# Moving the turn and the down projection of the hidden activations one slot later, on TensorE and ScalarE

## The chip, the cores and the metric

The kernel runs on one core of a Trainium2 chip. The metric is the device time of one execution, in microseconds (us), as the median over several executions. The profile is of one execution.

## What is computed

Input x has 4 sequences of 1024 tokens with 128 features. The block is a selective state-space layer, a layer norm, a gated feed-forward layer whose operands are quantised to FP4 in blocks of 16 and back, and a second layer norm:

```python
u  = silu(conv3(x))                          # 3 taps over time
B, C = split(u @ W_bc + b_bc)                # 16 states each
dt = softplus((u @ W_dt + b_dt) @ W_dtp + b_dtp)
h[t] = exp(A * dt[t]) * h[t-1] + B[t] * x[t] * dt[t]
y  = sum_n C[t, n] * h[t, :, n] + x * Dcoeff
x1 = layernorm(x + y)
g  = silu(fp4(x1) @ fp4(w_gate).T) * (fp4(x1) @ fp4(w_up).T)      # 352 wide
out = layernorm(x1 + fp4(g) @ fp4(w_down).T)
```

## The kernel before

The 4096 tokens are cut into eight units of 512 (two per sequence). A step handles five units at once, each at another stage: `a` is the next unit (transposed input, convolution, u, dt, C), `s` the one whose scan runs, `f` the one before it (residual, x1, quantisation of x1, gate and up products), `g` and `h` the two before that (quantisation of the hidden activations; then their down projection and the output norm). Step i has s = unit i. A unit `h` exists in steps 3 to 7; `a` exists in steps 0 to 6. In step 3 unit 3 is scanned, in which the scan goes on from unit 2's last state.

Each step has 16 slots, one for each scan (group k of states and channels). Every engine runs one program through them; its order is written out by hand. The table `AT` says in which slot an operation stands, and inside a slot the order is that of the calls in `step`. An engine takes its instructions in that order: one that waits on a semaphore holds up all behind it.

The parts that matter here, by the tile they write:

- VectorE: `db` (L913, B times dt times x, one per 4 slots), the 16 scans (`states`, L929), `u_feat` (slot 4, L947), `dtx` (L940), the quantisation of x1 (from slot 7, L852 `qx_amax`) and the gate tiles (`hidden`, L982 and L987, slot 15 and slots 0 to 2 of the next step).
- GpSimd: eight `product` pairs (L677, one per odd slot), the four operations that finish `xq` (L706, L693, L698, L717), those that finish `hq` (L723, L693, L698, L736), and the two layer norms' `rstd` (L685 and L687): the one for x1 in slot 4, the one for the output in slot 8. It waits there for ScalarE's variance of the output (`act variance`, slot 8).
- ScalarE: one `ps_decay` per slot, two slots ahead of the scan (L460); `r_feat` (L557), the three copies of the turned hidden activations (`hq_t`, L582), `tanh_c` (L522), two softplus activations with a table load on either side (L529, L530), `x1` (L563, slot 6; printed as `x`), the two variances (L544), `c_rep` (L536, slots 8 to 11), `y_out` (L595, slot 11).
- TensorE: the convolution's taps (L1173), the sums over states (L1149, L1152, into `ps_y`), B spread over partitions (L1193, `ps_b`), the residual (L1203), the turns of `hq` (L1247: three chunks of 128, 128 and 96 columns through one PSUM bank, `ps_f2`, each waiting until ScalarE has copied the last), z (L1179, the input of dt), the down projection (L1231 and L1233), C spread over partitions (L1186, `ps_prep`).

The down projection waits for the third copy, and C0 stands behind it on TensorE. `hq_t` chunk j is copied in slot `act hq` + j, and turned in slot `pe hq` + j; the four tiles of the down projection stand in two halves, in the slots `pe down`. In one slot TensorE first does B (`spread_b`), then the sums (`sum_states`), then these calls; ScalarE first does its decay, then `gate(f)`, `down` and `prep`:

```python
if g is not None:
    gate(g, k + GROUPS)
if f is not None:
    gate(f, k)
if h is not None:
    down(h, k, ps_f2, (hidden_done, g.at(TILES, TILES)))
if a is not None:
    prep(a, 1 - p, k)
```

Of the kernel before, what the change touches and what calls it, by code (L numbers as in the profile page):

```python
# [73 lines left out]

AT = {
    "pe x": 0, "pe conv": (1, 2), "pe z": 4, "pe B": (11, 15, 3, 7), "pe C": (7, 8, 9, 10),
    "pe sum": (7, 11, 15, 2), "pe r": 3, "pe xq": 13, "pe tiles": 14, "pe hq": 2, "pe down": (5, 6),
    "act x": 1, "act tanh": 3, "act dt": 5, "act C": (8, 9, 10, 11),
    "act r": 3, "act r variance": 4, "act x1": 6, "act xq": 13, "act tiles": 14, "act hq": 3,
    "act variance": 8, "act y": 11,  # L80
    "dve u": 4, "dve dtx": 6, "dve tiles": 15,
    "dve x quant": {0: (7, False), 1: (7, False), 2: (8, True), 4: (10, True), 5: (10, False)},
# [1278 lines left out]
```

## Time and profile before

| | |
|---|---|
| median of 3 executions | 389.62 us |
| lowest and highest | 388.86 and 394.41 us |
| the profiled execution | 388.86 us |
| span in its trace | 387.1 us |
| mean granted TensorE clock | 0.899 of full |

The span runs from the first instruction to the last; 1.8 us of the execution lie around it. In the trace, step 3 begins with the scan at 128.82 us, step 4 at 169.82, step 5 at 209.66, step 6 at 250.97 and step 7 at 290.85. An "x4" in a row of the trace is a run of four like instructions merged; an fp32 product shows as two matmuls.

### The profile page before, as it was taken

How to read it: one execution, taken by the hardware profiler on the slowest of the kernel's cores; microseconds unless marked ns; L12 is line 12 of the kernel's file. 1: busy time of each engine (PE TensorE's matmuls, PEld its weight loads, DVE VectorE, ACT ScalarE, POOL GpSimd, SP SyncE). 2: the span in 40 equal slices, each digit the busy share in tenths (PEclk: the TensorE clock that was granted, in tenths of full speed). 3: DMA queues.
4: the chain of work that ended last, by engine and by line, in shares of the span. 5: the costliest groups of instructions: out<-in, count | busy, mean ns of one | idle time of the engine just before them, and what ended most of it. 6: DMA issues, size and time to landing. Idle time of an engine off the chain costs nothing.

```text
span 387.1 us, 3984 instructions
## 1 busy us (share of the span) xinstructions
PE 267.1 (69%) x1130; PEld 124.3 (32%) x1130; DVE 328.6 (85%) x378; ACT 215.6 (56%) x490; POOL 292.6 (76%) x171
## 2 busy tenths in 40 slices
PE   2557759668766869588867887678768571774783
PEld 1123213113212335144512362236232441243373
DVE  4776979999999988989898999999897997537870
ACT  3354836864666459545964496547853553132234
POOL 0083647677498999799879987998989798947542
PEclk9968999699969999989998999899979895887798
DMA  3740550370046004700272009200820000000001
GB/s 64 160 111 2 122 124 0 68 176 0 2 96 151 1 0 90 166 16 2 50 168 54 2 8 206 58 3 1 176 68 2 0 0 28 0 3 1 27 2 54
DMA packets 19246, 21.86 MB, mean 56 GB/s; under 512 B 6096, under 2 KB 15128, under 8 KB 19224
## 3 DMA queue, kind: packets, MB, share of 16 engines
q1 hardware_dynamic: 18504, 21.05, 24.0%
q10 hardware_dynamic: 720, 0.56, 0.8%
q8 instruction: 9, 0.15, 0.1%
q14 instruction: 13, 0.11, 0.1%
HBM read 2.72 MB, written 2.10 MB: 12 GB/s over the span
## 4 chain that ended last, share of the span: by engine, by line
PE 27%; DVE 24%; ACT 15%; POOL 14%; issue 12%; SPq 4%; DMA 2%; POOLq 0%; DVEq 0%; ACTq 0%
DVE states L929 9%; DVE db L913 8%; PE ps_b L1193 4%; PE ps_f L1218 3%; ACT ps_decay L460 3%; SPq L417 3%; PE ps_prep L1173 3%; PE ps_f L1226 2%; POOL product L677 2%; PE ps_y L1152 2%; POOL xq L717 2%; DVE hidden L982 2%; POOL qx_norm L693 2%; POOL qx_norm L698 2%; DMA dt_rep<-dtx 2%
## 5 line engine op out<-in xcount | busy, mean ns | idle before, releaser
L677 POOL TENSOR_TENSOR product<-states,c_rep 128x1024 f32<-128x1024 f32 x64 | 151.7, 2375 | 30.8 <-DVE states L929 29.9
L460 ACT ACTIVATE ps_decay<-dt_rep,aneg 128x512 f32<-128x512 f32 x128 | 87.9, 694 | 57.0 <-DVE states L929 53.9
L929 DVE TENSOR_TENSOR_SCAN states<-ps_decay,states,db 128x512 f32<-128x512 f32 x64 | 79.2, 1259 | 2.9 <-POOL product L677 2.9
L913 DVE SCALAR_TENSOR_TENSOR db<-ps_b,bbc_rep,dt_rep 128x2048 f32<-128x2048 f32 x31 | 72.3, 2331 | 6.0 <-PE ps_b L1193 3.9
L929 DVE TENSOR_TENSOR_SCAN states<-ps_decay,db 128x512 f32<-128x512 f32 x64 | 75.5, 1202 | 0.2
L1193 PE MATMUL ps_b<-u_feat,wbc_rep 128*128 128x512 f32 x64 | 41.0, 728 | 15.5 <-DVE db L913 15.5
L1186 PE MATMUL ps_prep<-u_feat,wbc_rep 128*128 128x512 f32 x56 | 31.6, 645 | 15.9 <-ACT c_rep L536 15.8
L1218 PE MATMUL ps_f<-gate_t,xq_t 128*128 128x352 f32 x64 | 31.6, 580 | 13.4 <-DVE hidden L982 7.9
L1152 PE MATMUL ps_y<-product,gather 128*32 128x512 f32 x256 | 38.0, 669 | 3.7 <-POOL product L677 3.7
L574 ACT ACTIVATE gate_tanh<-ps_f 128x352 f32<-128x352 f32 x32 | 14.8, 464 | 45.0 <-PE ps_f L1218 45.0
L1226 PE MATMUL ps_f<-up_t,xq_t 128*128 128x352 f32 x64 | 29.0, 540 | 0.7 <-ACT y_out L595 0.7
L536 ACT ACTIVATE c_rep<-ps_prep,bbc_rep 128x512 f32<-128x512 f32 x28 | 19.5, 695 | 16.1 <-PE ps_prep L1186 16.0
L982 DVE SCALAR_TENSOR_TENSOR hidden<-gate_tanh,ps_f 128x352 f32<-128x352 f32 x32 | 16.1, 502 | 14.3 <-ACT gate_tanh L574 14.3
L1210 PE MATMUL ps_f<-ident,xq 128*128 128x128 f32 x32 | 6.4, 335 | 27.3 <-POOL xq L717 27.3
L1173 PE MATMUL ps_prep<-x_feat,tap_diag 128*128 128x512 f32 x42 | 21.3, 615 | 4.2 <-ACT x_feat L516 4.2
L1193 PEld LDWEIGHTS ps_b<-u_feat,wbc_rep 128*128 128x128 f32 x64 | 13.3, 225 | 30.0 <-DVE db L913 20.3
L1186 PEld LDWEIGHTS ps_prep<-u_feat,wbc_rep 128*128 128x128 f32 x56 | 8.4, 188 | 40.2 <-ACT c_rep L536 32.7
L1218 PEld LDWEIGHTS ps_f<-gate_t,xq_t 128*128 128x128 f32 x64 | 10.9, 211 | 31.8 <-DVE hidden L982 17.3
L1247 PE MATMUL ps_f<-ident,hq 128*128 128x128 f32 (+1 forms) x60 | 9.8, 289 | 13.5 <-ACT hq_t L582 6.4
L687 POOL TENSOR_TENSOR rstd<-var_eps,power 128x4 f32<-128x4 f32 x16 | 17.9, 1119 | 1.3
L736 POOL TENSOR_TENSOR hq<-qh_norm,qh_scale 128x1408 f32<-128x1408 f32 x7 | 18.1, 2591 | 0.9 <-DVE qh_norm L877 0.9
L987 DVE TENSOR_TENSOR hidden<-hidden,ps_f 128x352 f32<-128x352 f32 x32 | 16.7, 521 | 1.9 <-PE ps_f L1226 0.7
(169 smaller groups left out, 502.6 us busy)
## 6 DMA issues: line engine op xcount, KB each, us to landing
dt_rep<-dtx SPq DMA_DIRECT2D x124, 128.0 KB, 2.4
x_tok<-in_L_attn_x SPq DMA_DIRECT2D x8, 256.0 KB, 3.0
out<-y_out SPq DMA_DIRECT2D x8, 256.0 KB, 2.3
dt_rep<-dtx ACTq DMA_DIRECT2D x4, 128.0 KB, 3.7
hidden<-in_L_ffn_w_down SPq DMA_DIRECT2D x1, 176.0 KB, 3.3
x_feat<-in_L_attn_x SPq DMA_DIRECT2D x8, 0.5 KB, 2.6
hidden<-in_L_ffn_w_gate SPq DMA_DIRECT2D x1, 128.0 KB, 2.8
hidden<-in_L_ffn_w_up SPq DMA_DIRECT2D x1, 128.0 KB, 2.6
```

The costliest lines, as they stand in the source:

```text
L460: nc.scalar.activation(ps_decay[BANK_OF[k]][:], dt_rep[p][:, c, 0, :], ACT.Exp, scale=aneg[:, c, m:m + 1]).then_inc(decay_done, 1)
L536: nc.scalar.activation(c_rep[o][:, m, :], ps_prep[:], ACT.Identity, bias=bbc_rep[:, 1, m:m + 1]).then_inc(prep_evac, 1)
L677: nc.gpsimd.tensor_tensor(product[:, j % PRODUCTS], states[p][:, first:first + 2, :], over(c_rep[p][:, j // SET_PAIRS, :], 2), ALU.mult).t ...
L913: nc.vector.scalar_tensor_tensor(out=db[m % DB][:], in0=over(ps_b[:], QUADS), scalar=bbc_rep[:, 0, m:m + 1], in1=dt_rep[p][:, :, 1, :], op ...
L929: nc.vector.tensor_tensor_scan(out=states[p][:, k % ring, :], data0=ps_decay[BANK_OF[k]][:], data1=db[k // QUADS % DB][:, k % QUADS, :], i ...
L982: nc.vector.scalar_tensor_tensor(out=hidden[:, i, :], in0=gate_tanh[:, i % 2, :], scalar=1.0, in1=ps_f1[:, 0:INNER], op0=ALU.add, op1=ALU. ...
L1152: last = nc.tensor.matmul(ps_y[c * E:(c + 1) * E, :], gather[:], product[:, (m * SET_PAIRS + c // 2) % PRODUCTS, c % 2, :], start=False, s ...
L1173: last = nc.tensor.matmul(ps_prep[:], tap_diag[:, tap], x_feat[o][:, tap:tap + UNIT], start=(tap == 0), stop=(tap == 2))
L1186: nc.tensor.matmul(ps_prep[:], wbc_rep[:, 1, m], u_feat[o][:], start=True, stop=True)\
L1193: nc.tensor.matmul(ps_b[:], wbc_rep[:, 0, m], u_feat[o][:], start=True, stop=True).then_inc(b_mm, 1)
L1218: nc.tensor.matmul(ps_f1[:, 0:INNER], xq_t[:, i * 128:(i + 1) * 128], gate_t[:], start=True, stop=True).then_inc(gate_mm, 1)
L1226: nc.tensor.matmul(ps_f2[:, 0:INNER], xq_t[:, i * 128:(i + 1) * 128], up_t[:], start=True, stop=True).then_inc(up_mm, 1)
```

## The change

The three turns of `hq` move from TensorE's slots 2 to 4 to slots 3 to 5, their copies on ScalarE from slots 3 to 5 to slots 4 to 6, and the two halves of the down projection from slots 5 and 6 to 6 and 7. Nothing is added or taken away. In the last part of the program (after step 7) the calls are written out, and their order stays.

```diff
-    "pe sum": (7, 11, 15, 2), "pe r": 3, "pe xq": 13, "pe tiles": 14, "pe hq": 2, "pe down": (5, 6),
+    "pe sum": (7, 11, 15, 2), "pe r": 3, "pe xq": 13, "pe tiles": 14, "pe hq": 3, "pe down": (6, 7),
...
-    "act r": 3, "act r variance": 4, "act x1": 6, "act xq": 13, "act tiles": 14, "act hq": 3,
+    "act r": 3, "act r variance": 4, "act x1": 6, "act xq": 13, "act tiles": 14, "act hq": 4,
```

TensorE in slots 2 to 5 of step 3, before (`ps_f<-ident,hq` is a turn, `x3` repeats the row for the other tiles):

```order
L1247 MATMUL ps_f<-ident,hq 128x128 [waits hidden_done,hq_done]
L1247 MATMUL ps_f<-ident,hq 128x128 x3
L1173 MATMUL ps_prep<-x_feat,tap_diag 128x512 x2
L1193 MATMUL ps_b<-u_feat,wbc_rep 128x512 [waits db_done]
L1203 MATMUL ps_f<-center,r_feat 128x128 [waits silu_done,res_done]
L1203 MATMUL ps_f<-center,r_feat 128x128 x3
L1247 MATMUL ps_f<-ident,hq 128x128 [waits hq_evac]
L1247 MATMUL ps_f<-ident,hq 128x128 x3
L1247 MATMUL ps_f<-ident,hq 96x128 [waits hq_evac]
L1247 MATMUL ps_f<-ident,hq 96x128 x3
L1179 MATMUL ps_prep<-u_feat,wz 128x512 [waits u_done]
```

The same place after:

```order
L1173 MATMUL ps_prep<-x_feat,tap_diag 128x512 x2
L1193 MATMUL ps_b<-u_feat,wbc_rep 128x512 [waits db_done]
L1203 MATMUL ps_f<-center,r_feat 128x128 [waits silu_done,res_done]
L1203 MATMUL ps_f<-center,r_feat 128x128 x3
L1247 MATMUL ps_f<-ident,hq 128x128 [waits hidden_done,hq_done]
L1247 MATMUL ps_f<-ident,hq 128x128 x3
L1247 MATMUL ps_f<-ident,hq 128x128 [waits hq_evac]
L1247 MATMUL ps_f<-ident,hq 128x128 x3
L1179 MATMUL ps_prep<-u_feat,wz 128x512 [waits u_done]
L1247 MATMUL ps_f<-ident,hq 96x128 [waits hq_evac]
L1247 MATMUL ps_f<-ident,hq 96x128 x3
```

The first turn has moved behind the taps, B and the residual, and the third behind z.

ScalarE in slots 5 and 6 of step 3, after:

```order
L460 ACTIVATE ps_decay<-dt_rep,aneg 128x512 [waits scan_done]
L582 ACTIVATE hq_t<-ps_f 128x512 [waits down_mm]
L529 ACT_TABLE_LOAD [waits dt_in1,dt_in2,dt_in0,dt_in3,dtx_done]
L529 ACTIVATE dtx<-ps_prep,bz 128x512 [waits prep_mm]
L530 ACTIVATE ps_prep<-ps_prep,bz 128x512
L460 ACT_TABLE_LOAD
L460 ACTIVATE ps_decay<-dt_rep,aneg 128x512 [waits scan_done]
L563 ACTIVATE x_2<-ps_f,rstd 128x128 [waits rstd_done0]
L563 ACTIVATE x_2<-ps_f,rstd 128x128 x3
L582 ACTIVATE hq_t<-ps_f 96x512 [waits down_mm]
```

The third copy (96x512) stood before the first of the two table loads; it now stands behind both, the softplus pair, a decay and x1.

TensorE in slots 6 and 7 of step 3, after:

```order
L1231 MATMUL ps_f<-x_0,ident 128x128 [waits hq_evac]
L1233 MATMUL ps_f<-down_t,hq_t 128x128 x3
L1231 MATMUL ps_f<-x_0,ident 128x128
L1233 MATMUL ps_f<-down_t,hq_t 128x128 x3
L1193 MATMUL ps_b<-u_feat,wbc_rep 128x512 [waits db_done]
L1149 MATMUL ps_y<-x_feat,skip_diag 32x512 [waits product_done,res_done]
L1149 MATMUL ps_y<-x_feat,skip_diag 32x512 x3
L1152 MATMUL ps_y<-product,gather 32x512 x4
L1231 MATMUL ps_f<-x_0,ident 128x128
L1233 MATMUL ps_f<-down_t,hq_t 128x128 x3
L1231 MATMUL ps_f<-x_0,ident 128x128
L1233 MATMUL ps_f<-down_t,hq_t 128x128 x3
```

All four tiles stood ahead of B; now two stand behind the sums, directly ahead of C0.

## Rows read from the trace of the kernel before

**Rows 1.** The page, part 1: busy time of each engine.

```profile
PE 267.1 (69%) x1130; PEld 124.3 (32%) x1130; DVE 328.6 (85%) x378; ACT 215.6 (56%) x490; POOL 292.6 (76%) x171
```

**Rows 2.** VectorE's instructions grouped by line, 128 to 296 us; last column: idle before.

```profile
L982 DVE SCALAR_TENSOR_TENSOR hidden<-gate_tanh,ps_f 128x352 f32<-128x352 f32 x18 | 9.0, 499 | 5.2 <-ACT gate_tanh L574 5.2
...
L947 DVE SCALAR_TENSOR_TENSOR u_feat<-tanh_c,ps_prep 128x512 f32<-128x512 f32 x4 | 2.8, 688 | 1.7 <-ACT tanh_c L522 1.7
L852 DVE TENSOR_REDUCE qx_amax<-x 128x32 f32<-128x512 f32 x4 | 2.7, 687 | 4.1 <-ACT x L563 4.1
```

**Rows 3.** TensorE in order of time, step 3: start, length (us), idle before in brackets.

```profile
138.88 0.66 PE L1247 MATMUL ps_f<-ident,hq 128*128 128x128 f32 x4 [1.48 <-POOL hq L736]
139.38 1.88 PE L1173 MATMUL ps_prep<-x_feat,tap_diag 128*128 128x512 f32 x4
...
146.07 0.47 PE L1231 MATMUL ps_f<-x,ident 128*128 128x128 f32 x2
...
149.73 1.02 PE L1193 MATMUL ps_b<-u_feat,wbc_rep 128*128 128x512 f32 x2
...
152.53 1.13 PE L1186 MATMUL ps_prep<-u_feat,wbc_rep 128*128 128x512 f32 x2
154.49 1.13 PE L1186 MATMUL ps_prep<-u_feat,wbc_rep 128*128 128x512 f32 x2 [0.83 <-ACT c_rep L536]
...
164.27 0.63 PE L1210 MATMUL ps_f<-ident,xq 128*128 128x128 f32 x4 [2.99 <-POOL xq L717]
```

**Rows 4.** ScalarE in order of time, step 3.

```profile
144.06 0.61 ACT L582 ACTIVATE hq_t<-ps_f 128x512 f32<-128x512 f32 x1
...
145.41 0.59 ACT L582 ACTIVATE hq_t<-ps_f 96x512 f32<-96x512 f32 x1
...
150.49 1.12 ACT L563 ACTIVATE x<-ps_f,rstd 128x128 f32<-128x128 f32 x4
```

**Rows 5.** GpSimd in order of time, step 3.

```profile
154.13 0.86 POOL L685 TENSOR_TENSOR var_eps<-var,eps 128x4 f32<-128x4 f32 x1
...
156.21 2.55 POOL L677 TENSOR_TENSOR product<-states,c_rep 128x1024 f32<-128x1024 f32 x1
160.59 1.16 POOL L693 TENSOR_TENSOR qx_norm<-qx_norm,qx_magic 128x512 f32<-128x512 f32 x1 [1.83 <-DVE qx_magic L873]
...
164.08 2.36 POOL L677 TENSOR_TENSOR product<-states,c_rep 128x1024 f32<-128x1024 f32 x1
```

**Rows 6.** VectorE in order of time, ends of steps 3 and 4.

```profile
163.98 2.32 DVE L913 SCALAR_TENSOR_TENSOR db<-ps_b,bbc_rep,dt_rep 128x2048 f32<-128x2048 f32 x1
166.48 2.46 DVE L929 TENSOR_TENSOR_SCAN states<-ps_decay,states,db 128x512 f32<-128x512 f32 x2 [0.18 <-POOL product L677]
...
204.22 2.32 DVE L913 SCALAR_TENSOR_TENSOR db<-ps_b,bbc_rep,dt_rep 128x2048 f32<-128x2048 f32 x1
```

**Rows 7.** ScalarE in order of time, step 4.

```profile
186.05 0.59 ACT L582 ACTIVATE hq_t<-ps_f 96x512 f32<-96x512 f32 x1
```

**Rows 8.** TensorE in order of time, steps 1 and 2.

```profile
56.19 1.97 PE L1193 MATMUL ps_b<-u_feat,wbc_rep 128*128 128x512 f32 x2 [4.66 <-DVE db L913]
...
59.88 0.66 PE L1164 MATMUL ps_prep<-ident,x_tok 128*128 128x128 f32 x4
...
71.28 2.08 PE L1193 MATMUL ps_b<-u_feat,wbc_rep 128*128 128x512 f32 x2 [3.41 <-DVE db L913]
...
76.86 1.12 PE L1186 MATMUL ps_prep<-u_feat,wbc_rep 128*128 128x512 f32 x2
```

**Rows 9.** Step 2's stretch: engines' busy us, then PEclk (granted clock), DMA share, GB/s.

```profile
71.00:77.00 6.00, 5.72 (x19) 1.24 (x20) 5.71 (x9) 4.55 (x9) 3.62 (x3) 0.52 0.45 98
```

**Rows 10.** ScalarE in order of time, step 7.

```profile
309.65 1.11 ACT L563 ACTIVATE x<-ps_f,rstd 128x128 f32<-128x128 f32 x4
```

**Rows 11.** GpSimd in order of time, step 7.

```profile
317.54 0.19 POOL L685 TENSOR_TENSOR var_eps<-var,eps 128x4 f32<-128x4 f32 x1
...
323.19 1.15 POOL L693 TENSOR_TENSOR qx_norm<-qx_norm,qx_magic 128x512 f32<-128x512 f32 x1 [1.74 <-DVE qx_magic L873]
```

## The prediction

> **What bounds the kernel now.** I read the page's busy times first: VectorE works 85% of the span and GpSimd 76% [rows 1]. Then I took VectorE by line over the four full steps that have all five units (steps 3 to 6, 128 to 296 us). It idles 11 us there, nearly all of it before three lines: 5.2 us before the gate tiles, 1.7 before u (for ScalarE's tanh) and 4.1 before the quantisation of x1 (for ScalarE's x1) [rows 2]. So VectorE sets the pace, and waits some 2.7 us in a step of 40. TensorE and ScalarE are not busy enough to bound anything; what counts is when their results come. Therefore the change has to be worked out as a new timetable of one step, and I follow it to the place where VectorE or GpSimd next waits.
>
> **What the change gives.** In step 3 TensorE stood 1.48 us waiting for `hq` before the first turn, and the turn took it 0.50 more before the taps could start, at 139.38 [rows 3]. The taps now start at 137.40, 1.98 us earlier. B, the residual product and, on ScalarE, tanh follow them, all 1.98 earlier, so VectorE's wait for tanh ahead of u can go. The variance of the residual ended where the second copy began, at 144.06 [rows 4], now at 142.08. The first copy of `hq` goes in there. The second follows as the third followed the second before, 1.35 us later, at 143.43; z lies beside that. From the last copy ahead of the table load to x1 it was 5.08 us (145.41 to 150.49), mostly two table loads and the softplus pair [rows 4]. So x1 begins at 148.51, 2.0 us earlier, and VectorE's wait for it goes too. The gain in the first half of a step is at most these two waits, 1.7 + 4.1 over four steps [rows 2], some 1.5 us a step.
>
> **What the change costs.** The third copy stands behind x1 now. x1 takes 1.0, so the copy begins at 149.51 where it began at 145.41. The down projection started 0.66 after it (146.07) [rows 3], and starts now at 150.17. TensorE does its last turn right after the second copy, which ends at 144.0, and needs 0.7 for it, so it stands idle for some 5.4 us. Then: two tiles (half of 149.73 - 146.07 = 3.66, so 1.83), B and the sums (149.73 to 152.53, 2.80), two tiles (1.83). C0 starts at 156.63 instead of 152.53, 4.1 us late [rows 3]. Two things hang on it.
>
> The first is GpSimd. The variance of the output waits for the whole down projection, and takes 1.0: it ends at 157.65. GpSimd's norm of the output was at 154.13 [rows 5] and waits now, with three queues behind it: the product pair (156.21, now about 158.95), xq and all that follows. GpSimd had 1.83 us of slack before the xq codes [rows 5]. It is used up: the pair ends at 161.3, and from the codes' start to the next pair it is 3.49, so that pair starts at 164.8 instead of 164.08, 0.7 us late. In odd steps VectorE's last two scans wait for just this pair, as the ring of states holds four [rows 6]. So step 3 ends 0.7 us late, whatever VectorE gained in between.
>
> The second is C. C0 to C3 come 1.96 us apart, each waiting for ScalarE's copy of the last [rows 3], and the next unit's B waits behind C3. With C0 at 156.63 C3 is at 162.4, B at 163.3 to 164.4, and db at 164.4 instead of 163.98 [rows 6]: less than the 0.7 of GpSimd. In even steps it is this that decides. In step 4 the last copy was at 186.05 [rows 7]. The first turn had waited less there (1.0 us), and the second copy has to wait for a decay and this for scan 4, so the second copy now begins at 184.9 by my timetable, 1.15 before the last one of before. x1 is then 5.08 later at 190.0, the third copy at 191.0, C0 7.12 later (the same distance as in step 3, 145.41 to 152.53) at 198.1, B at 204.8, and db at 205.8 instead of 204.22 [rows 6]: 1.6 us late.
>
> **The clock.** In the trace, waits of TensorE of 3.4 and 4.7 us were followed by slow work. After 3.41 us idle, B, the sums and the way to C0 took 5.58 us (71.28 to 76.86), where step 3 needs 2.80 for the same: 2.8 us lost. After 4.66 us idle, B and one group of sums took 3.69 (56.19 to 59.88), about two thirds of the 2.80 at full clock: 1.8 lost [rows 8]. The granted clock in the first of these was 0.52, the lower level, 1.2 GHz [rows 9]. The new wait of 5.4 us lies directly ahead of the down projection, and C0 is at the end of it. I bound the loss by these two, 1.8 and 2.8 us, and take the middle, 2.3, for each step. I work from start to start here, as the starts of one engine add up. The Trainium skill's "TensorE: Matmul & The Clock Gate", section "HAM oscillation", tells of a kernel that waited before every tile and restarted each at the low clock, and prices it as half of the time spent at it. By that the 71 to 77 us stretch, 5.6 us long, would be 2.8; the sum would be 2 us larger than mine.
>
> The late group also does something good. Before, TensorE idled 2.99 us ahead of the turn of xq [rows 3] and ran slowly after it, and this is what VectorE waited for at a gate tile once a step, the 5.2 us of [rows 2]. Now C3, B and sums fill that gap: xq comes at 164.8 or later, and TensorE is busy to about 165. I take these waits as gone.
>
> **The sum.** Steps 3 and 5: 0.7 + 2.3 = 3.0 us each. Steps 4 and 6: 1.6 + 2.3 = 3.9 each. Together 13.8, less the 5.2 of the gate tiles: 8.6. Step 7 has no unit a, so no z, softplus, table loads or C. x1 was at 309.65 [rows 10]. The third copy is now behind it at 310.65, the down projection at 311.3, complete 6.46 later at 317.8, the variance at 318.8; GpSimd's norm was at 317.54 and had 1.74 us of slack after its product pair [rows 11], so the 1.3 us are hidden. Cost 0. Steps 0 to 2 have no unit h, and the last part keeps its order: 0. So 8.6 us on the 388.86 of the profiled execution, which is 0.8 below the median: 397.5 us. SyncE's queue has one store per step that waits for `y_out`, ahead of the next x; y gets 2 to 5 us later, and the next x is not turned before slot 0 of the following step, so I take it as hidden. The replication of dt and x*dt starts a good 1 us earlier and was not waited for in these steps.
>
> **Rivals.** (a) The clock stays up, or drops without effect: 8.6 less 4 x 2.3 gives 388.3, no change. For it: some of the work at the new place might run before the clock falls. Against it: both long waits in [rows 8] had their price. (b) Faster: the late down projection is hidden, GpSimd's slack is larger than I think, and the step keeps the gains. Then the waits of 1.7 + 4.1 go, and the 5.2 at the gate tiles perhaps: 383.1 down to 377.9. It needs C0's 4.1 us of delay not to reach db or the pair; it decides at GpSimd's wait of 1.83 [rows 5], which is smaller than the 2.7 by which its pair comes late. (c) Heavier: the waits at the gate tiles stay, since the xq chain itself is later by what GpSimd is (0.7 to 3 us): 397.5 + 5.2 = 402.7. (d) Slower on the main path by my account but with the loss at its upper bound: 4 x 0.5 more, 399.5; with the lower bound 395.5.
>
> **How the numbers follow.** The forecast with its bounds (394 to 400) 0.60; (a) 0.18; (b) 0.08; (c) 0.14. The range goes from just under (a) to (c): 387.5 to 402.5. A change of 2%, 7.8 us, is about what a measurement can tell here: slower than 397.4 is half of the forecast's chance and all of (c), 0.43; faster than 381.8 is most of (b), 0.05; the rest is 0.52. My forecast lies on that line.
>
> **What would show it.** In the trace after: tanh and u right behind the last operations before them, x1 about 2 us earlier relative to the step's first scan; TensorE idle for about 5 us before L1231, released by ScalarE's `hq_t`; the granted clock low in the down projection; GpSimd waiting 3 to 7 us at L685 for L544; VectorE waiting for C's side: at decays 11 to 13, at db (L913 from `ps_b`) or at scan 14 for L677; no wait at the gate tiles. It would be wrong if the third copy came before x1 in time by some slack that I don't see, if the clock stays at full, or if VectorE's gains carry over into the next step instead of being lost in its wait for db and the pair.

## The result

| | before | after |
|---|---|---|
| median | 392.01 us (4 executions beside the changed kernel) | 403.81 us (403.14 to 405.36, 4 executions) |
| ratio after/before | | 1.0323, interval 1.0274 to 1.0372 |
| the profiled execution | 388.86 us, clock 0.899 | 403.82 us, clock 0.877 |

The change makes the kernel 3.2% slower, by some 12 us. I had forecast 397.5 us, 7.9 above the 389.62 that were then the median, within 387.5 to 402.5. The direction is right; the size is not, and the measured time lies outside the range. Medians are over all executions, ratios leave out those that are over 1.5% above the fastest of their kernel.

The span of the profiled execution grew by 14.9 us, from 387.1 to 402.0. Reading the start of the first scan of each step tells where. "Rest" is from the start of step 7 to the end, and steps 0 to 2 are everything before step 3:

| us | steps 0-2 | step 3 | 4 | 5 | 6 | rest |
|---|---|---|---|---|---|---|
| before | 128.8 | 41.00 | 39.84 | 41.31 | 39.88 | 96.2 |
| after | 129.8 | 44.81 | 43.31 | 45.24 | 43.41 | 95.5 |

So 14.7 us are in the four full steps (162.0 before, 176.8 after). The 0.9 in steps 0 to 2 is hardly an effect of the change, which does not touch them: over the profiled executions of all kernels here step 0 takes 36.4 to 40.3 us, step 1 some 33.0 or 34.4 and step 2 37.4 or 38.2. So the four full steps are the better ruler below, beside the medians.

### The profile page after: what moved, and what is told of

Same layout as the page of the kernel before. It is cut to its first block, busy times and chain, and to the rows that moved or that the text cites. A ratio compares the mean times of both kernels' runs of the same rounds, so it can differ in the third digit from the quotient of the medians.

```text
span 402.0 us, 3984 instructions
## 1 busy us (share of the span) xinstructions
PE 276.5 (69%) x1130; PEld 131.6 (33%) x1130; DVE 332.3 (83%) x378; ACT 214.8 (53%) x490; POOL 288.3 (72%) x171
## 3 DMA queue, kind: packets, MB, share of 16 engines
HBM read 2.72 MB, written 2.10 MB: 12 GB/s over the span
## 4 chain that ended last, share of the span: by engine, by line
PE 31%; POOL 27%; ACT 13%; issue 11%; DVE 10%; SPq 4%; DMA 3%; POOLq 0%; DVEq 0%; ACTq 0%
POOL product L677 8%; PE ps_f L1233 5%; PE ps_b L1193 5%; POOL qh_norm L698 4%; POOL qh_norm L693 4%; DVE states L929 3%; PE ps_y L1152 3%; DVE db L913 3%; SPq L417 3%; PE ps_prep L1173 3%; PE ps_f L1231 2%; PE ps_y L1149 2%; POOL xq L717 2%; POOL rstd L687 2%; POOL qx_norm L698 2%
## 5 line engine op out<-in xcount | busy, mean ns | idle before, releaser
L1193 PE MATMUL ps_b<-u_feat,wbc_rep 128*128 128x512 f32 x64 | 43.2, 764 | 14.7 <-DVE db L913 14.5
L1218 PE MATMUL ps_f<-gate_t,xq_t 128*128 128x352 f32 x64 | 30.1, 554 | 14.5 <-DVE hidden L982 8.9
L685 POOL TENSOR_TENSOR var_eps<-var,eps 128x4 f32<-128x4 f32 x16 | 3.6, 223 | 44.4 <-ACT hq_t L544 39.6
L574 ACT ACTIVATE gate_tanh<-ps_f 128x352 f32<-128x352 f32 x32 | 14.9, 465 | 36.8 <-PE ps_f L1218 36.8
L1231 PE MATMUL ps_f<-x,ident 128*128 128x128 f32 x44 | 12.3, 371 | 23.2 <-ACT hq_t L582 23.2
L544 ACT ACTIVATE hq_t<-ps_f 128x128 f32<-128x128 f32 x22 | 5.8, 278 | 40.2 <-PE ps_f L1233 40.2
L1226 PE MATMUL ps_f<-up_t,xq_t 128*128 128x352 f32 x64 | 26.3, 494 | 0.7 <-ACT y_out L595 0.7
L1233 PE MATMUL ps_f<-down_t,hq_t 128*128 128x128 f32 (+1 forms) x120 | 23.2, 348 | 0.0
L1193 PEld LDWEIGHTS ps_b<-u_feat,wbc_rep 128*128 128x128 f32 x64 | 13.4, 231 | 29.7 <-DVE db L913 18.2
L1233 PEld LDWEIGHTS ps_f<-down_t,hq_t 128*128 128x128 f32 (+1 forms) x120 | 21.5, 262 | 0.0
L1218 PEld LDWEIGHTS ps_f<-gate_t,xq_t 128*128 128x128 f32 x64 | 10.5, 203 | 32.2 <-DVE hidden L982 21.9
L1186 PEld LDWEIGHTS ps_prep<-u_feat,wbc_rep 128*128 128x128 f32 x56 | 8.6, 195 | 37.3 <-ACT c_rep L536 33.2
```

The source lines that it names most:

```text
L1186: nc.tensor.matmul(ps_prep[:], wbc_rep[:, 1, m], u_feat[o][:], start=True, stop=True)\
L1193: nc.tensor.matmul(ps_b[:], wbc_rep[:, 0, m], u_feat[o][:], start=True, stop=True).then_inc(b_mm, 1)
L1218: nc.tensor.matmul(ps_f1[:, 0:INNER], xq_t[:, i * 128:(i + 1) * 128], gate_t[:], start=True, stop=True).then_inc(gate_mm, 1)
L1226: nc.tensor.matmul(ps_f2[:, 0:INNER], xq_t[:, i * 128:(i + 1) * 128], up_t[:], start=True, stop=True).then_inc(up_mm, 1)
L1233: last = nc.tensor.matmul(bank[:, columns], hq_chunk(j, rows), down_t[0:rows, j, :], start=False, stop=(j == 2))
```

## The profile after

TensorE in order of time, step 3 of the changed kernel (start, length, idle before in brackets), answers to [rows 3]:

```profile
138.31 1.98 PE L1173 MATMUL ps_prep<-x_feat,tap_diag 128*128 128x512 f32 x4
...
143.77 0.66 PE L1247 MATMUL ps_f<-ident,hq 128*128 128x128 f32 x4 [1.29 <-ACT hq_t L582]
...
145.12 0.63 PE L1247 MATMUL ps_f<-ident,hq 128*96 128x128 f32 x4
151.20 0.80 PE L1231 MATMUL ps_f<-x,ident 128*128 128x128 f32 x2 [5.45 <-ACT hq_t L582]
...
154.77 1.92 PE L1193 MATMUL ps_b<-u_feat,wbc_rep 128*128 128x512 f32 x2
...
160.36 1.02 PE L1186 MATMUL ps_prep<-u_feat,wbc_rep 128*128 128x512 f32 x2
...
181.52 1.06 PE L1152 MATMUL ps_y<-product,gather 128*32 128x512 f32 x8
```

Step 3 starts 0.94 later than before (129.76 against 128.82), so 0.94 is to be taken off to compare. The taps come at 137.37 (forecast 137.40). The wait of TensorE ahead of the down projection is 5.45 us (forecast 5.4). C0 comes at 159.42 where it came at 152.53: 6.9 late, forecast 6.4.

The granted clock in windows of 2 us of the changed kernel (busy us of PE, PEld, DVE, ACT, POOL, then PEclk, DMA share, GB/s):

```profile
148.00:150.00 2.00, 0.00 (x0) 0.00 (x0) 2.00 (x3) 1.99 (x4) 2.00 (x2) 0.94 0.00 0
150.00:152.00 2.00, 0.80 (x3) 0.80 (x4) 1.72 (x5) 2.00 (x6) 1.99 (x2) 0.50 0.72 156
152.00:154.00 2.00, 2.00 (x11) 2.00 (x11) 2.00 (x3) 0.34 (x1) 1.95 (x2) 0.50 0.81 174
154.00:156.00 2.00, 2.00 (x7) 1.11 (x6) 2.00 (x3) 0.00 (x0) 0.00 (x0) 0.50 0.57 123
156.00:158.00 2.00, 2.00 (x17) 0.41 (x16) 1.59 (x2) 0.00 (x0) 0.00 (x0) 0.86 0.94 211
```

The clock falls during the idle stretch and is at its lower level, 1.2 GHz (0.50), for the first half of the down projection and B; B takes 1.92 us there, 1.02 at the full clock [rows 3].

ScalarE in the same stretch, answers to [rows 4]:

```profile
145.08 1.28 ACT L529 ACT_TABLE_LOAD   x1
...
149.55 1.12 ACT L563 ACTIVATE x<-ps_f,rstd 128x128 f32<-128x128 f32 x4
150.55 0.59 ACT L582 ACTIVATE hq_t<-ps_f 96x512 f32<-96x512 f32 x1
...
160.56 0.28 ACT L544 ACTIVATE hq_t<-ps_f 128x128 f32<-128x128 f32 x1 [8.23 <-PE ps_f L1233]
```

x1 and the third copy are where they were forecast: 148.61 and 149.61 without the 0.94, forecast 148.51 and 149.51. Then ScalarE stands 8.23 us at the variance of the output, with C0's copy behind it.

GpSimd in the same step, and on to the next, answers to [rows 5]:

```profile
152.89 1.06 POOL L706 TENSOR_TENSOR qx_norm<-x,qx_inv 128x512 f32<-128x512 f32 x1
161.78 0.20 POOL L685 TENSOR_TENSOR var_eps<-var,eps 128x4 f32<-128x4 f32 x1 [7.83 <-ACT hq_t L544]
...
163.04 2.34 POOL L677 TENSOR_TENSOR product<-states,c_rep 128x1024 f32<-128x1024 f32 x1
165.35 1.15 POOL L693 TENSOR_TENSOR qx_norm<-qx_norm,qx_magic 128x512 f32<-128x512 f32 x1
...
179.10 2.36 POOL L677 TENSOR_TENSOR product<-states,c_rep 128x1024 f32<-128x1024 f32 x1
...
206.01 0.20 POOL L685 TENSOR_TENSOR var_eps<-var,eps 128x4 f32<-128x4 f32 x1 [7.91 <-ACT hq_t L544]
```

GpSimd waits 7.83 us for the variance at L685 (forecast 3 to 7) and has no slack left behind it: the xq codes follow the pair directly, where there were 1.83 us in [rows 5].

VectorE over the four full steps (129.7 to 306.5 us), grouped as in [rows 2]:

```profile
L929 DVE TENSOR_TENSOR_SCAN states<-ps_decay,states,db 128x512 f32<-128x512 f32 x32 | 40.3, 1264 | 8.3 <-issue 4.4 <-POOL product L677 3.8
L929 DVE TENSOR_TENSOR_SCAN states<-ps_decay,db 128x512 f32<-128x512 f32 x32 | 38.5, 1208 | 7.3 <-issue 4.6 <-ACT ps_decay L460 2.7
L913 DVE SCALAR_TENSOR_TENSOR db<-ps_b,bbc_rep,dt_rep 128x2048 f32<-128x2048 f32 x16 | 37.5, 2343 | 2.5 <-PE ps_b L1193 2.2
...
L982 DVE SCALAR_TENSOR_TENSOR hidden<-gate_tanh,ps_f 128x352 f32<-128x352 f32 x16 | 7.9, 496 | 0.1
...
L852 DVE TENSOR_REDUCE qx_amax<-x 128x32 f32<-128x512 f32 x4 | 2.7, 686 | 1.0 <-ACT x L563 1.0
L947 DVE SCALAR_TENSOR_TENSOR u_feat<-tanh_c,ps_prep 128x512 f32<-128x512 f32 x4 | 2.7, 678 | 0.0
```

The waits of [rows 2] at the gate tiles and at u are gone (0.1 and 0.0), that for x1 fell from 4.1 to 1.0. In their place there are 15.6 us ahead of scans, 2.5 ahead of db; in all VectorE waits 20.6 us in these steps, 10.3 before. It is also busy longer, 156.1 us where it was 151.7, most of it at one operation (L871 `qh_magic`, 6.6 us where it was 3.7); why was not looked into, and experiment 5 shows that VectorE's own time costs nothing here. More than half of the scans' wait stands under "issue", which does not name what it waits for; the order of time shows it better. VectorE, scans 11 to 15 of step 3:

```profile
162.96 1.28 DVE L929 TENSOR_TENSOR_SCAN states<-ps_decay,states,db 128x512 f32<-128x512 f32 x1 [2.17 <-issue]
165.42 2.63 DVE L929 TENSOR_TENSOR_SCAN states<-ps_decay,states,db 128x512 f32<-128x512 f32 x2 [1.18 <-POOL product L677]
...
171.23 2.46 DVE L929 TENSOR_TENSOR_SCAN states<-ps_decay,states,db 128x512 f32<-128x512 f32 x2 [0.71 <-POOL product L677]
```

**A loop without VectorE.** Scan 11 (162.96) waits for a decay that ScalarE computes at 162.15 behind the variance and C0's copy; scans 12 and 14 wait for GpSimd's pairs. All three stand behind the late down projection. The norm at L685 starts at 161.78, 206.01, 250.33 and 294.67: 44.2 to 44.3 us apart, the mean length of a step now. From one to the next the trace has this chain with no idle time but the handovers (the rows above are from it). GpSimd: norm, pairs, the rest of `xq` and `hq`, up to the pair at 179.10, on which the sums at 181.52 wait (19.74 us). TensorE and ScalarE: sums, taps, B, residual to the variance of the residual at 186.28 (4.76). ScalarE: variance, two copies and a decay (2.99), the softplus group (4.48), x1 (1.00). The third copy to the down projection at 195.40 (0.65). The down projection with B and the sums in it, partly at the low clock (9.39). Variance, norm (1.22). Together 44.23. VectorE does nothing in this chain that costs time. What closes it is the third copy behind x1: it puts softplus and x1 between the residual and the down projection.

## The experiments

Each takes the changed kernel or the one before and edits one or two things. "Steps" is the sum of the steps 3 to 6 in the trace of the one profiled execution: 162.0 us before, 176.8 after. The ratio is to the kernel before on the same chip.

**1. The third copy alone back in its old place** (slot 5, ahead of the table load); the rest of the change stays.

```diff
-                    if slot == AT["act hq"] + j:
+                    if slot == AT["act hq"] + (j if bank is not ps_f2 else min(j, 1)):
```

> The changed kernel with one thing put back: ScalarE's third copy of hq stands in slot 5 behind the second, ahead of the table load, as before the change. TensorE's order stays changed. If the whole cost comes from the third copy standing behind softplus and x1, the down projection starts right after the table load begins, about 0.6 us ahead of where it stood before the change, and the time is at or a little below that of the kernel before: 385 to 390 us. If TensorE's new order by itself costs (two tiles behind B and the sums), 394 us or more stays.

Measured: 388.41 us (10 executions), ratio 0.9957 (0.9921 to 0.9992); steps 161.4. The profiled execution took 393.60 us; its steps 0 to 2 are 5.2 longer than in the trace of the kernel before, which accounts for the distance to the median. The down projection starts 16.1 to 17.7 us into its step where the changed kernel has 20.8 to 21.8. All of the loss hangs on this one copy. The other seven moves (three turns, two copies, the two halves of the down projection) together gain 0.1 to 0.8%.

**2. TensorE kept busy in the wait.** Five extra products (ten matmuls, their result unused) behind the third turn of the changed kernel.

```diff
                         last.then_inc(down_mm, 1)
+                        if j == 2 and bank is ps_f2:
+                            for _ in range(5):
+                                nc.tensor.matmul(ps_y[:], wbc_rep[:, 0, 0], u_feat[0][:], start=True, stop=True)
```

> The changed kernel with five matmuls of 128x512 (one fp32 product each, into ps_y, which nothing reads before it is overwritten) on TensorE in each of the five steps with unit h, right behind the third turn, where TensorE stood idle for 5.45 us. They fill about 4.6 us and fit into the wait. If the low clock behind the wait costs, the 9.16 us from the first tile of the down projection to C0 fall back to the 6.46 us of before, and as this stretch lies on a closed loop, all 2.7 us come back in each of four steps: 393 us. If the slow work has another cause, such as the replication DMAs that run at the same time, the time stays at 403 to 404 us.

Measured: 398.74 us, ratio 1.0250 (1.0184 to 1.0317); steps 168.8, so 7.9 less than without them. TensorE in order of time in this kernel, step 3:

```profile
149.77 4.46 PE L1252 MATMUL ps_y<-u_feat,wbc_rep 128*128 128x512 f32 x10
155.37 0.49 PE L1231 MATMUL ps_f<-x,ident 128*128 128x128 f32 x2 [1.15 <-ACT hq_t L582]
...
161.96 1.02 PE L1186 MATMUL ps_prep<-u_feat,wbc_rep 128*128 128x512 f32 x2
```

The down projection starts just as late, but C0 comes 6.59 us behind it, not 9.16; all four steps have 6.59. Its clock (same columns as above):

```profile
156.00:158.00 2.00, 2.00 (x15) 1.46 (x14) 2.00 (x3) 0.51 (x1) 2.00 (x2) 1.00 0.91 203
158.00:160.00 2.00, 2.00 (x17) 0.42 (x16) 2.00 (x3) 0.00 (x0) 0.13 (x1) 1.00 0.96 209
```

The DMA share is over 0.9 here and the work runs at full pace, so it is the clock and not the transfers that made it slow in the changed kernel. Three steps are 2.6 to 2.7 us shorter; step 6 is as long as without the filler, since there the clock fell later, between C1 and B (last section). Step 7, which has the filler too, gave nothing: the rest is 1.1 us longer. So the time stayed above the 393 us expected.

**3. The output norm two slots later on GpSimd** (changed kernel; slot 10 in place of 8), so that the pair and the codes go ahead of it.

```diff
-    "pool r norm": 4, "pool x norm": 8, "pool xq": 10, "pool h norm": 6, "pool norm": 8,
+    "pool r norm": 4, "pool x norm": 8, "pool xq": 10, "pool h norm": 6, "pool norm": 10,
```

> The changed kernel with GpSimd's norm of the output in slot 10 instead of slot 8, behind xq, so that the fifth product pair and xq no longer wait for the late variance. Theory 1, two loops of nearly the same length: GpSimd's part (44.2 us a step) is cut, but ScalarE still stands at the variance, C and the next unit's B are as late as before, and that loop through db, scans 14 to 15, the gate tiles and the sums is 43.3 us: 400 us. Rival: GpSimd's wait of 7.9 us is the cost, and without it the steps go back to VectorE's 40 to 41 us: 389 to 392 us.

Measured: 403.20 us, ratio 1.0363 (1.0311 to 1.0415); steps 175.5. VectorE in order of time in this kernel, from scan 12 of step 3:

```profile
164.04 1.28 DVE L929 TENSOR_TENSOR_SCAN states<-ps_decay,states,db 128x512 f32<-128x512 f32 x1 [0.62 <-ACT ps_decay L460]
165.94 1.28 DVE L929 TENSOR_TENSOR_SCAN states<-ps_decay,states,db 128x512 f32<-128x512 f32 x1 [0.62 <-ACT ps_decay L460]
...
174.91 0.52 DVE L982 SCALAR_TENSOR_TENSOR hidden<-gate_tanh,ps_f 128x352 f32<-128x352 f32 x1 [0.75 <-ACT gate_tanh L574]
```

GpSimd's wait is not the cost by itself. Freed of it, the step is 43.9 us on average in place of 44.2: the waits move from the product to the decays, which stand on ScalarE between the copies of C. I read this as a second chain almost as long as the first, down projection, C0 to C3, next B; the reading is not tested by itself, and 403.2 us is 3 more than it had led me to expect.

**4. Both, 2 and 3 together.**

> The changed kernel with both the filler matmuls (clock kept up behind the wait) and GpSimd's norm in slot 10. A full step took 44.2 us in the changed kernel, 41.8 with the filler alone (three of its four steps; in the fourth the clock fell elsewhere) and 43.9 with the later norm alone. If two loops of nearly equal length bind, one through GpSimd's norm and one through C and db, and both hold the slow stretch, then each cut alone leaves the other, and both together give 43.9 - 2.7 = 41.2 us a step, 12 us less than the changed kernel: 391 to 393 us. Rival: the two cuts overlap, and the second adds nothing to the filler's gain: 397 to 399 us.

Measured: 395.42 us, ratio 1.0117 (1.0035 to 1.0199); steps 168.4. Three steps are at 41.0 to 41.5, 0.4 to 1.7 longer than in the kernel before; in step 5 (44.49) the clock fell in the stretch of C. But the filler alone leaves as little: its three undisturbed steps are 0.9 to 1.2 us longer than before, and the sum of the four is 168.8 there, 168.4 here. So in the steps the clock makes up all but some 1 us each of the loss, and nothing is shown to be added by the norm. The median is 3.3 us lower than with the filler alone, with intervals that just overlap (1.0117, up to 1.0199, against 1.0250, from 1.0184); both stay above the 391 to 393 us expected. The second chain thus stays a reading.

**5. and 6. More work for VectorE**: two extra operations ahead of scan 9 in each full step, in the changed kernel and in the one before. They take 1.3 to 1.4 us a step in the latter; in the former they take 2.1, but the operation behind them (`qh_magic`) is 0.8 shorter. VectorE's busy time in the four steps grows by 4.5 us in the changed kernel and by 4.8 in the one before.

```diff
                 for k in range(GROUPS):
+                    if k == 9 and h is not None and a is not None:
+                        for t in (pad, pad2):
+                            nc.vector.scalar_tensor_tensor(out=t[:], in0=over(center[:], 4), scalar=1.0,
+                                                           in1=over(center[:], 4), op0=ALU.add, op1=ALU.mult)
```

> The changed kernel with two more VectorE operations of 128x512 (about 0.6 us each, on spare buffers) in slot 9 of steps 3 to 6. Theory: the changed kernel's step is a closed loop without VectorE (GpSimd from its norm to the last product pair, TensorE's sums, taps and residual, ScalarE's variance, copies, softplus, x1 and third copy, the down projection, the variance, GpSimd's norm). VectorE waits 2.2 us at scan 11, so the 1.2 us are swallowed: 403 to 405 us. Rival, as the prediction reckoned: VectorE's own time counts one for one, 4 x 1.2 = 4.8 us more: 408 to 409 us.

> The kernel before, with the same two extra VectorE operations in slot 9 of steps 3 to 6. Theory: here VectorE is in the loop, and each step grows by the 1.2 us of the pair: 4.8 us more, 394 to 396 us. Rival: the waits of 1.3 us at a gate tile (which come from TensorE's slow stretch behind the wait for xq) swallow it, as the waits in the changed kernel did: 390 to 391 us.

Measured: after, 404.34 us, ratio 1.0387 (1.0334 to 1.0440), steps 176.9; 0.1 more than without, for 4.5 us of added work. In the kernel before, 396.78 us, ratio 1.0142 (1.0070 to 1.0215), steps 170.2; 8.2 more, for 4.8. The granted clock is lower in these steps too, 0.90 where it was 0.95. VectorE's time counts at least in full before, and not at all after. In the trace of the first the added work goes into waits: the one of 0.41 us ahead of db in slot 10 is gone, and the one ahead of scan 11 is shorter, 1.52 where it was 2.17:

```profile
164.37 1.28 DVE L930 TENSOR_TENSOR_SCAN states<-ps_decay,states,db 128x512 f32<-128x512 f32 x1 [1.52 <-issue]
```

**7. and 8. More work for GpSimd**: one extra operation of 1.04 us ahead of slot 13 in each full step.

```diff
                 for k in range(GROUPS):
+                    if k == 13 and h is not None and a is not None:
+                        nc.gpsimd.tensor_tensor(pad[:], over(ident[:], 4), over(ident[:], 4), ALU.mult)
```

> The changed kernel with one more GpSimd operation of 128x512 (about 1.06 us, on a spare buffer) in slot 13 of steps 3 to 6, between the norm and the last product pair, on the stretch where GpSimd has no wait. Theory: it is in the closed loop, so each step grows by all of it, 4 x 1.06 = 4.2 us: 407 to 409 us, and the steps take 45.3 us. Rival: GpSimd waits 7.9 us a step for the variance, and that swallows it: 403 to 405 us.

> The kernel before, with the same extra GpSimd operation in slot 13 of steps 3 to 6. There GpSimd waited 1.8 us for the xq codes and about 1 us for the residual's variance in each step, so it should be swallowed mostly: 390 to 392 us. If GpSimd bounds the kernel before as well (its pair released the last scans of odd steps, with a wait of 0.18 us), it grows by up to 4.2 us: 394 us.

Measured: after, 405.27 us, ratio 1.0366 (1.0304 to 1.0429), steps 178.3, 1.5 more. Before, 392.76 us, ratio 1.0049 (0.9987 to 1.0111), steps 164.3, 2.3 more. Of the 1.5 after, 0.8 lie in step 3 ahead of the first extra operation, where the taps came 1.5 us later into the step. Taken from norm to norm, which leaves this out, a round takes 44.5 to 44.7 us in place of 44.2 to 44.3: only 0.1 to 0.4 of the 1.04 added. The sums and the down projection do come 1.0 later into each step behind an extra operation, as a loop through GpSimd demands. But the way from the down projection to C0 is shorter (8.93, 8.65, 8.51, 8.44 where it was 9.16 to 9.29), which gives back 2.4 of the 4.2 us. The windows of step 4 show how. The changed kernel first, then the one with the extra work:

```profile
194.00:196.00 2.00, 0.60 (x3) 0.61 (x4) 1.64 (x4) 2.00 (x7) 2.00 (x2) 0.53 0.61 131
200.00:202.00 2.00, 2.00 (x14) 0.43 (x16) 1.48 (x2) 0.00 (x0) 0.00 (x0) 0.76 0.96 211
```

```profile
194.00:196.00 2.00, 0.00 (x0) 0.00 (x0) 1.90 (x3) 1.99 (x6) 2.00 (x1) 0.57 0.00 0
200.00:202.00 2.00, 2.00 (x9) 0.86 (x12) 1.98 (x4) 0.00 (x0) 0.00 (x0) 0.72 0.95 215
```

The clock falls at about 194.1 and 194.3 and is back at about 201.0 and 201.1 (worked out from 0.53 and 0.57, 0.76 and 0.72), so hardly later with the extra work. The down projection starts at 195.40 in the first and 196.79 in the second. It spends 5.6 us at the low clock there and 4.3 here; half of the difference is 0.65, and C0 comes 0.54 sooner behind it. So a round that gets longer ahead of the down projection gets part of it back from the clock. The test supports the loop in its first half only, and it is weak on the whole, since the time came out below the 407 to 409 us expected.

**9. and 10. Each engine's half of the change alone.**

```diff
# ScalarE alone, on the kernel before
-"act hq": 3,
+"act hq": 4,
# TensorE alone, on the kernel before
-"pe hq": 2, "pe down": (5, 6),
+"pe hq": 3, "pe down": (6, 7),
```

> The kernel before with ScalarE's half of the change alone: the copies of hq one slot later, TensorE's order as before. The third copy is again behind softplus and x1, and now z stands behind the third turn, which waits for the second copy. The down projection comes as a whole after the third copy and ahead of B. If the third copy's place is the cause, the steps are as long as in the changed kernel or a little longer (43 to 45 us): 401 to 406 us. If it needs both halves, 390 to 394 us.

> The kernel before with TensorE's half of the change alone. ScalarE's first copy stands ahead of tanh and waits now for the first turn behind taps, B and the residual, so tanh is about 1.5 us later than before instead of 2 us earlier, and u and VectorE wait for it: 1 to 2 us more a step, 393 to 398 us. The third copy is ahead of the table load, so the long wait of TensorE ahead of the down projection is absent. If TensorE's order were the cause of the loss, 401 us or more.

Measured: ScalarE alone 415.33 us, ratio 1.0593 (1.0486 to 1.0700), steps 185.6. TensorE alone 394.34 us, ratio 1.0080 (1.0034 to 1.0126), steps 168.2 but a shorter part behind them (94.8). ScalarE's half is worse than the whole change: the down projection then starts 23.6 to 24.3 us into its step, and all four tiles of it stand ahead of B. TensorE in order of time in that kernel, step 3:

```profile
149.11 0.64 PE L1247 MATMUL ps_f<-ident,hq 128*96 128x128 f32 x4 [0.69 <-ACT hq_t L582]
149.59 1.02 PE L1179 MATMUL ps_prep<-u_feat,wz 128*128 128x512 f32 x2
155.47 0.80 PE L1231 MATMUL ps_f<-x,ident 128*128 128x128 f32 x2 [4.86 <-ACT hq_t L582]
...
161.65 1.02 PE L1193 MATMUL ps_b<-u_feat,wbc_rep 128*128 128x512 f32 x2
```

z stands behind the third turn, so the softplus pair and x1 are late too. My expectation was too low by about 10 us; I had not carried this delay through B to db.

**11. and 12. A use of what was learnt**: three extra products (six matmuls, result unused; ten products in step 7) on TensorE in slot 12, where it idles ahead of the turn of `xq` [rows 3]; with the third copy back (experiment 1), and on the kernel before.

```diff
+                    if k == 12 and h is not None:
+                        pe.wait_ge(x1_done, f.at(1, 1))
+                        for _ in range(3 if a is not None else 10):
+                            nc.tensor.matmul(ps_f1[:], wbc_rep[:, 0, 0], u_feat[0][:], start=True, stop=True)
                     if g is not None:
                         gate(g, k + GROUPS)
```

> The third copy put back as in the first run, and three matmuls of 128x512 (into ps_f1, which is free then) on TensorE in slot 12 of steps 3 to 6, ten in step 7, where it waits for xq. If the 1.2 to 2.6 us that VectorE waits at a gate tile come from the low clock behind that wait, they go (1.70, 1.32, about 1 and 2.59 us in the trace of the run without filler), as far as the sums do not wait for GpSimd's last pair: 3 to 6 us less than that run, 383 to 386 us. Rival, as in the changed kernel, where the same waits went and only half of the time was seen: 386 to 388 us.

> The kernel before with the same filler ahead of the xq turns. VectorE's waits at the gate tiles were 0.84, 1.33, 0.82 and 2.19 us. If all of it counts, 5.2 us less: 384 to 386 us. If, as in the changed kernel, only about half arrives at the next step's sums, because GpSimd's queue (last pair, then hq) comes next, 2.6 us less: 387 to 388 us.

Measured: 388.69 us, ratio 0.9940 (0.9895 to 0.9984), steps 158.8, and 391.79 us, ratio 1.0049 (1.0000 to 1.0099), steps 162.3. With the copy back, the filler gives 2.6 us in the steps (161.4 to 158.8), all of it in steps 4 and 5, though the part behind them is 0.9 longer and the median no lower. On the kernel before it gives nothing. Both medians lie above the 388 us that I expected at most. VectorE by line in its full steps alone, in the kernel before (128.8 to 290.8 us) and, behind it, in `before_xq_filler`:

```profile
L982 DVE SCALAR_TENSOR_TENSOR hidden<-gate_tanh,ps_f 128x352 f32<-128x352 f32 x16 | 8.0, 498 | 3.0 <-ACT gate_tanh L574 3.0
```

```profile
L982 DVE SCALAR_TENSOR_TENSOR hidden<-gate_tanh,ps_f 128x352 f32<-128x352 f32 x16 | 8.0, 498 | 1.5 <-ACT gate_tanh L574 1.5
...
L947 DVE SCALAR_TENSOR_TENSOR u_feat<-tanh_c,ps_prep 128x512 f32<-128x512 f32 x4 | 2.8, 688 | 3.4 <-ACT tanh_c L522 3.4
```

The wait at the gate tiles fell by half, and the one for tanh doubled, 1.7 to 3.4. So even in the kernel before these waits were not VectorE's to give back: next stood TensorE, whose turn of `hq` ahead of the taps waits for GpSimd [rows 3]. That it is GpSimd's time that took the gain is argued, not shown; the next two experiments were to test it.

**13. and 14. Less work for GpSimd in the kernel before**, without and with the filler of slot 12. These two leave out part of the computation: the subtraction that ends the rounding of the hidden activations is done for a part of the columns only.

```diff
                 if slot == AT["pool h codes"]:
-                    code_sub(order_h, qh, TILES * INNER)
+                    code_sub(order_h, qh, TILES * BLOCK)
```

> The kernel before, with GpSimd's subtraction of the hidden activations' codes (L698, 128x1408, 2.86 us) cut to 64 columns in all steps; the rest of that subtraction is left out. GpSimd reaches its last pair and hq about 2.7 us earlier, so the first turn no longer waits 1.0 to 1.5 us for hq. If GpSimd's queue stands at the end of each step's beginning, C0 comes 1.0 to 1.5 us earlier from the sums on, and the full steps fall from 162.0 by 2 to 4 us: 386 to 389 us.

> The same with the filler of three matmuls ahead of the xq turns in steps 3 to 6. In the kernel before the filler took VectorE's waits at the gate tiles away and brought nothing. If GpSimd's hq took that gain, it arrives now: the three steps that start with such a wait (4, 5, 6) are shorter by 0.8 to 1.3 us each, and the full steps together by 2 to 3 us more than in the run without filler. If something else took it, both runs have the same steps within 0.5 us.

Measured: 383.72 us, ratio 0.9787 (0.9729 to 0.9845), steps 159.8, rest 91.7; and 381.47 us, ratio 0.9706 (0.9640 to 0.9772). GpSimd's time counts in the kernel before, in the full steps (2.2 us less) and more in the last part (4.5 less). The profiled execution of the second took 387.64 us, 6 above its median, and its steps are 161.6, so 1.8 longer than without the filler, not 2 to 3 shorter as expected. Of this 1.5 lie in step 3 ahead of the first filler, and 1.5 in step 4, where the clock fell in the stretch of C (at about 202 us). The intervals of the two overlap. That the filler pays once GpSimd is shorter is not shown.

**15. The best of these**: the third copy back, and the filler of slot 12 in steps 3 to 6 only.

```diff
-                    if k == 12 and h is not None:
+                    if k == 12 and h is not None and a is not None:
```

> The changed kernel with the third copy back in slot 5 and three filler matmuls ahead of the xq turns in steps 3 to 6, none in step 7. Full steps as in the run with the filler (158.8 us together against 162.0 before), and the rest as in the kernel before: 3.2 us less than before, 387 to 389 us against 390.6 to 391.9.

Measured: 387.90 us (386.90 to 389.64), ratio 0.9877 (0.9819 to 0.9935); steps 158.7. This version is 1.2% faster than the kernel before, with an interval below 1; that interval overlaps the one of experiment 1, so what the filler adds in it is shown by the steps, not by the median. VectorE's waits in its full steps:

```profile
L982 DVE SCALAR_TENSOR_TENSOR hidden<-gate_tanh,ps_f 128x352 f32<-128x352 f32 x16 | 7.9, 495 | 0.0
...
L852 DVE TENSOR_REDUCE qx_amax<-x 128x32 f32<-128x512 f32 x4 | 2.7, 687 | 4.8 <-ACT x L563 4.8
L947 DVE SCALAR_TENSOR_TENSOR u_feat<-tanh_c,ps_prep 128x512 f32<-128x512 f32 x4 | 2.7, 678 | 0.0
```

Only x1 is still waited for, 1.2 us a step.

## Why the prediction missed

The forecast was made of terms, and each can be set beside the traces (four full steps together, us):

| term | predicted | measured |
|---|---|---|
| from the sums of slot 2 to C0, without the clock | +18.0 | +18.6 |
| the clock | +9.2 | +10.5 |
| from C0 to the next step | -13.4 | -12.6 |
| credit for the waits at the gate tiles; measured: what the sums of slot 2 come earlier in their steps | -5.2 | -1.8 |
| step 7 and behind | 0 | -0.7 |
| steps 0 to 2 | 0 | +0.9 |
| sum | +8.6 | +14.9 |

The first three rows as predicted follow from its steps: C0 is 4.1 late in steps 3 and 5 and 4.9 in steps 4 and 6, both counted from the sums of slot 2; with the clock of 2.3 each that is 6.4 and 7.2; and 3.0 and 3.9 of it were to reach the next step. The measured ones come from the starts of the same instructions in both traces.

- **What the change gives** held: taps, tanh, x1 and the third copy within 0.1 us of the forecast in step 3, VectorE's wait for tanh gone, and 3.1 of the 4.1 us for x1.
- **The idle stretch of TensorE** held: 5.45 us, forecast 5.4.
- **The clock** fell as forecast, but the term was taken too small. The way from the down projection to C0 grew by 2.70, 2.72, 2.79 and 2.82 us. At the full clock the new order needs 6.59 (experiment 2) where the old one took 6.46, so 0.1 of each is the order and 2.6 to 2.7 the clock. I took the middle of 1.8 and 2.8. The nearer row was the one with B, sums and the whole way to C0 in it (71.28 to 76.86 in [rows 8]): it has the same work in it, and its 2.8 was the number to take. In step 3 TensorE worked from 151.20 to about 156.6 at 0.50. The Trainium skill's "TensorE: Matmul & The Clock Gate", section "HAM oscillation", prices a low clock as half of the time spent at it. By that the 5.4 us would cost 2.7, an estimate, and the trace agrees: 2.6. The clock makes 1.3 us of the miss.
- **GpSimd and C** held as mechanisms. VectorE waits for the product pair, for decays behind the copies of C and for db, all of which the prediction named. The steps lost 3.8, 3.5, 3.9 and 3.5 us, where 3.0, 3.9, 3.0 and 3.9 were forecast ahead of the credit: the larger loss is in steps 3 and 5, not in 4 and 6.
- **The failed step** is the last one ahead of the sum: "I take these waits as gone", and the 5.2 us taken off. The waits did go, to 0.1 us. But time that VectorE no longer waits is a gain only as long as VectorE sets the pace. The same prediction had the next step start when GpSimd's pair or TensorE's B is there, and neither is earlier because VectorE is early. Experiment 5 shows it from the other side: 4.5 us of added work on VectorE cost 0.1. What could be credited is only what starts the loop's own operations earlier: the sums of slot 2 come 1.8 us earlier in steps 4 to 6 together. The reading of [rows 2] was wrong as well: its window ends at 296 us, 5 into step 7. In the full steps alone (row under experiment 12) the gate tiles wait 3.0 us, and the other 2.2 of the 5.2 stand in step 7.
- **Step 7** was forecast at no cost, which held (the rest is 0.7 us shorter), though the clock was low there as well (0.50 from 324 to 330 us), which I had left out: GpSimd's norm waits 4.18 us, and later work takes it up.
- **The rivals.** (a), the clock without effect, is refuted by experiment 2. (b) is refuted by the result. (c) gave 402.7, the nearest number, but by another mechanism: it has the waits at the gate tiles stay, and they went. Its number is right since it is the forecast without the credit. (d), the clock at its upper bound alone, gives 399.5 and is half true. The corrections of the credit, of the rest and of the clock together, 8.6 + 5.2 - 1.8 - 0.7 + 1.3, give 12.6; the other 2.3 are the 0.9 of steps 0 to 2, 0.8 behind C0 and 0.6 ahead of it.

What stays open: when the clock falls in the stretch of C, whether the chain through C and the next B is a second loop (experiments 3 and 4), and whether it is GpSimd's time that keeps the gain of the filler in the kernel before.

## What to carry to other kernels

When a change makes another engine's result the thing that starts the next round, follow the loop once round, from an instruction to the same one a step later, and subtract only what makes an instruction on that loop earlier; waits that vanish on an engine off the loop were worth nothing here. A copy of 0.6 us moved behind a pair of table loads cost what stands between, on every engine that waits for it, and as TensorE had nothing to do meanwhile it paid a second time, in its clock. Before filling an idle stretch to keep the clock, look at who waits behind it: the same filler took 2.6 us out of the steps with the third copy back, and none in the kernel before, where VectorE's wait only moved from the gate tiles to tanh. And when rows are summed over a window, let it end where the stretch ends.

## What the runs showed of the hardware

- An idle stretch of TensorE of 5.45 us was followed by 5.4 us of work at 0.50 of the clock (1.2 GHz), with the DMA share between 0.57 and 0.81. With ten matmuls (4.46 us) in the stretch and only 1.15 us idle, the granted clock stayed 1.00, at a DMA share of 0.91 to 0.96.
- The clock also fell where no long wait was. In the kernel with the filler, step 6, it went down about where C2 starts (290.8, from the 0.70 below), with waits of only 0.95 and 0.78 us ahead of C1 and C2. TensorE in order of time, then the windows (same columns as above):

```profile
286.82 1.02 PE L1186 MATMUL ps_prep<-u_feat,wbc_rep 128*128 128x512 f32 x2
288.80 1.12 PE L1186 MATMUL ps_prep<-u_feat,wbc_rep 128*128 128x512 f32 x2 [0.95 <-ACT c_rep L536]
290.70 2.02 PE L1186 MATMUL ps_prep<-u_feat,wbc_rep 128*128 128x512 f32 x2 [0.78 <-ACT c_rep L536]
```

```profile
290.00:292.00 2.00, 1.30 (x2) 0.45 (x2) 1.32 (x2) 1.23 (x2) 2.00 (x2) 0.70 0.15 31
292.00:294.00 2.00, 1.22 (x2) 0.50 (x2) 0.54 (x1) 1.24 (x3) 1.92 (x2) 0.50 0.00 0
```

  TensorE works a little over half of the time there. The same stretch ran at 1.00 in the other three steps of that execution, so the fall is not the rule. It cost step 6 all that the filler had won in it.
- The first two steps differ from one profiled execution to the next (step 0: 36.4 to 37.3, 38.7 to 38.8 or 40.2 to 40.3 us; step 1: 32.9 to 33.1 or 34.4), though the edits do not touch them. That moves single executions by up to some 5 us (3.9 and 1.5 together).
